# The PE program of a pipelined attention and soft-tree kernel in another order

## The chip, the cores and the metric

The kernel runs on one core of a Trainium2 chip. A core has five engines that run their own in-order programs and meet through semaphores: PE (TensorE, matmuls and transposes), ACT (ScalarE), DVE (VectorE), POOL (GpSimd) and SP (SyncE, which only issues DMAs here). The metric is the device time of one launch in microseconds, as the median of several runs. Three runs of the kernel before took 516.78, 517.07 and 519.6 us.

## The reference

The input x has 32 batches of 256 rows of 128 numbers, all float32. Per batch:

```
x = x + layernorm(attention(layernorm(x)))      # 16 heads of 8, causal, softmax
x = x + layernorm(tree(layernorm(x)))

tree(x):   q = x Wq^T;  gate = sigmoid(q routers^T)        # 255 nodes, 8 levels
           leaf_prob = product of gate or 1-gate on the path to each of 256 leaves
           return (leaf_prob leaf_values) Wout^T + bias
```

## The kernel before, in words

The 32 batches go through a software pipeline. The program of each engine is a list of steps, and each step has 12 slots (`SLOTS`). A job has a time, such as `J_RET = 86`: batch b does it in step b + 86 // 12, slot 86 % 12. So one step holds work of up to eight batches, each at another stage. `for st in steps(): for slot in range(SLOTS)` stands in the program of every engine, and within a slot each engine takes its jobs in the order in which they are written there. No planner orders them.

The stages of a batch, in order: LN1 (statistics on DVE, rstd on POOL, scaling on ACT into xn); XT, the transpose of xn on PE and its copy on ACT; QK, the projection to queries and keys (PE). Q and K are then split into three bf16 parts: ACT copies the high part (hi), DVE subtracts it (rest, `T_QK_REST`), ACT copies the middle part (`T_QK_MID`), DVE subtracts again (low, `T_QK_LOW`). SP writes the parts to DRAM (spill, L340) and reads them back stacked, in twelve DMAs (L360 and L363, `T_STACK`), into kd and qs. V is projected on PE (L913, tiles of 128x64) and copied on ACT.

Scores are made in ten units per batch. In one of ten slots of a step (all but 3 and 9) PE makes a unit: matmuls of 64x64 tiles in bf16 that write scores for the row maxima of one batch into `smax[n % 2]`, and, interleaved with them, scores with the maximum subtracted for another batch into `sexp[m % 2]`. DVE reduces the first to maxima, and ACT takes the exponential of the second (L612, 128x512, ten per step). Both have two PSUM banks: PE waits, before a unit, until DVE has read the unit before the last (`max_done`, L985) and until ACT has (`exp_done`, L992):

```
if m >= 2 or be.has(1):
    pe.wait_ge(exp_done, be.count(UNITS, m - 1))
```

The ten maxima of a batch are split into three bf16 parts on DVE (L766 to L773, `T_MSPLIT`), transposed on PE (M, L920), copied on ACT (mrows), and put into qs by two DMAs of SP (L347, `T_MROWS`). PV0 to PV3 multiply the exponentials by V in tiles of 128x32 in f32 (L1017). Then ACT copies the sum (oraw, `T_ORAW`), PE transposes it (O), DVE divides (onorm), and there follow OT, Y (output projection), LN2, the first sum x1 (POOL, L428), X1T, Z (gates, with tanh on ACT, L583), the tree's products on DVE (L682, L686), LPT (transposes of the leaf probabilities), RET (L972, L973: leaf values), LN4, the second sum on POOL (L442) and the store (L368).

The jobs of PE outside the score units and PV are called misc jobs. They write the three banks `misc[slot % 3]`, and each first waits for the reader of the job that had the bank before. In the program before, the misc job of a slot stands ahead of the slot's unit, and PV behind it. By slot, PE's step is:

```
0: X1T, unit    1: unit            2: RET, unit, PV0   3: Z
4: O, unit      5: M, unit, PV1    6: OT, unit         7: V, unit
8: Y, unit, PV2 9: XT             10: LPT, unit       11: QK, unit, PV3
```

On ACT the readers of the misc jobs stand in each slot ahead of the exponential, and `rest` on DVE ahead of the slot's maxima.

Of the kernel before, what the change touches and what calls it, by code (L numbers as in the profile page):

```python
# [33 lines left out]
ALU = mybir.AluOpType  # L34
# [39 lines left out]
T_ORAW = 60  # L74
# [15 lines left out]
assert len({t % SLOTS for t in MISC_JOBS}) == len(MISC_JOBS)  # L90

# [69 lines left out]
def sandwich_kernel(nc, x, w_qkv, w_o, Wq, routers, leaf_keys, leaf_values, Wout_w, Wout_b, out):  # L161
# [3 lines left out]
    with ExitStack() as ctx:  # L165
# [280 lines left out]
        def _(act):  # L446
# [45 lines left out]
            for st in steps():  # L492
                for slot in range(SLOTS):
# [16 lines left out]
                    b = st.batch(slot, J_QK)  # L510
                    if b:
                        act.wait_ge(qk_ps, b.count(1, 1))
                        if b.has(2):
                            act.wait_ge(spilled[b.two], b.turns_of(2, 16, 2))
                        copy(parts[b.two][:, 0::3, :], misc[slot % MISC_BANKS][:, :].rearrange("p (a n) -> p a n", a=2)
                             ).then_inc(hi_ready, 1)
                    b = st.batch(slot, T_QK_MID)
                    if b:
                        act.wait_ge(rest_ready, b.count(1, 1))
                        copy(parts[b.two][:, 1::3, :], rest[b.two][:, :, :]).then_inc(mid_ready, 1)  # L520
# [4 lines left out]
                    b = st.batch(slot, J_V)  # L525
                    if b:
                        act.wait_ge(v_ps, b.count(1, 1))
                        if b.has(4):
                            act.wait_ge(pv_ps, b.count(4, -12))
                        else:  # L530
                            act.wait_ge(buffers_set, 1)
                        for ab in range(2):
                            rows = slice(64 - 64 * ab, 128 - 64 * ab)
                            last = copy(vaug[b.four][rows, :, :, 16 * ab:16 * ab + DK],
                                        misc[slot % MISC_BANKS][rows, 0:256].rearrange("p (s h d) -> p s h d", s=STRIPS, d=DK))
                        last.then_inc(v_ready, 1)
                    b = st.batch(slot, J_M)
                    if b:
                        act.wait_ge(m_ps, b.count(1, 1))
                        if b.has(2):  # L540
                            act.wait_ge(mrows_in[b.two], b.turns_of(2, 32, 2))
                        copy(mrows[b.two][:, :], m_view(slot)).then_inc(mrows_ready, 1)
                    b = st.batch(slot, T_ORAW)
                    if b:
                        act.wait_ge(pv_ps, b.count(4, 4))
                        if b.has(2):
                            act.wait_ge(o_ps, b.count(1, -1))
                        copy(oraw[b.two][:, :], pvps[:, :]).then_inc(oraw_ready, 1)
# [44 lines left out]
                    b = st.batch(slot, J_RET)  # L593
                    if b:
                        act.wait_ge(ret_ps, b.count(1, 1))
                        mean_squares(3, b, misc[slot % MISC_BANKS])
                        copy(ret[b.two][:, :, :].rearrange("p t n -> p (t n)"), misc[slot % MISC_BANKS][:, 0:256]
                             ).then_inc(ret_ready, 1)
                    b = st.batch(slot, T_LN4_NORM)
                    if b:  # L600
                        act.wait_ge(rstd_step[3], b.count(2, 2))
                        if b.has(2):
                            act.wait_ge(out_ready, b.count(1, -1))
                        act.wait_ge(ret_ready, b.count(1, 1))
                        scale_rows(3, b, retn[b.two], ret[b.two], retn_ready)
                    for n in range(UNITS):
                        b = st.batch(slot, T_EXP + UNIT_SLOT[n])
                        if b:
                            act.wait_ge(sexp_ps, b.count(UNITS, n + 1))
                            if b.has(2):  # L610
                                act.wait_ge(pv_ps, b.count(4, -8 + 2 * (n // GROUP_UNITS) + 2))
                            nc.scalar.activation(probs[b.two][:, n, :], sexp[n % 2][:, :], ACT.Exp,  # L612
                                                 scale=float(DK) ** -0.5).then_inc(exp_done, 1)

        @block.vector
        def _(dve):
# [73 lines left out]
            for st in steps():  # L690
                for slot in range(SLOTS):
# [4 lines left out]
                    b = st.batch(slot, T_QK_REST)  # L696
                    if b:

                        dve.wait_ge(hi_ready, b.count(1, 1))
                        if b.has(2):  # L700
                            dve.wait_ge(lo_ready, b.count(1, -1))
                        nc.vector.tensor_tensor(rest[b.two][:, :, :],
                                                misc[J_QK % MISC_BANKS][:, :].rearrange("p (a n) -> p a n", a=2),
                                                parts[b.two][:, 0::3, :], ALU.subtract).then_inc(rest_ready, 1)
# [50 lines left out]

                    b = st.batch(slot, T_LN1_STATS)
# [36 lines left out]
        def _(pe):  # L793
# [82 lines left out]

            for st in steps():
                for slot in range(SLOTS):
                    bank = misc[slot % MISC_BANKS]
# [4 lines left out]
                    if any(st.batch(slot, t) for t in MISC_JOBS):  # L884

                        for before in range(slot - MISC_BANKS, slot - SLOTS - 1, -MISC_BANKS):
                            t = next((t for t in MISC_JOBS if (t - before) % SLOTS == 0), None)
                            b = t and st.batch(before, t)
                            if b:
                                read, per, plus = misc_read[t]  # L890
                                pe.wait_ge(read, b.count(per, plus))
                                break

                    b = st.batch(slot, J_XT)
                    if b:
                        pe.wait_ge(xn_ready, b.count(2, 2))
                        for t in range(2):
                            last = nc.tensor.transpose(bank[:, 128 * t:128 * t + 128], xn[b.two][:, t, :], ident[:, :])  # L898
                        last.then_inc(xT_ps, 1)
                    b = st.batch(slot, J_QK)  # L900
                    if b:
                        if not b.has(1):
                            pe.wait_ge(wqkv_copied, 3)
                        pe.wait_ge(xT_ready, b.count(1, 1))
                        for j in range(2):
                            last = mm(bank[:, 256 * j:256 * j + 256], wqk[:, j, :], xT[b.two][:, :], True, True)
                        last.then_inc(qk_ps, 1)
                    b = st.batch(slot, J_V)
                    if b:
                        pe.wait_ge(xT_ready, b.count(1, 1))  # L910
                        for strip in range(STRIPS):
                            for ab in range(2):
                                last = mm(bank[64 - 64 * ab:128 - 64 * ab, STRIP * strip:STRIP * strip + STRIP],  # L913
                                          xT[b.two][:, STRIP * strip:STRIP * strip + STRIP],
# [134 lines left out]
```

## Time and profile before

| | |
|---|---|
| median of three runs | 517.07 us |
| profiled execution, its own time | 515.97 us |
| its span, first to last instruction | 514.2 us |
| mean granted TensorE clock | 0.964 |
| busy: PE, DVE, ACT, POOL | 466.1, 417.5, 428.3, 182.7 us |

An engine is busy while an instruction of it runs. Matmuls and ACT's instructions overlap their followers a little, so the start-to-start time of two instructions is what one of them costs the engine. In the profile an f32 matmul stands as two records, for two passes over the same operands.

### The profile page before, as it was taken

Reading aid. Unit: us, or ns where it says so; the run is one execution under the profiler, and the core shown is the slowest. Engines: PE = TensorE matmul, PEld = TensorE weight load, DVE = VectorE, ACT = ScalarE, POOL = GpSimd, SP = SyncE. Lnnn points to the kernel's source line nnn. Section 1 sums busy time; section 2 is a strip of 40 time slices with the busy share of each in tenths; the row PEclk is TensorE's granted clock in tenths of the full one; section 3 lists DMA queues with packets and bytes.
Section 4 is the critical chain, followed back from the end, with each engine's and each line's share of the span. In section 5 each row is a group of like instructions: output and inputs, shape, how many; then the busy total and the mean of one; then the engine's idle time right before and its main releaser. Section 6 shows DMA issues by size and latency. Waiting matters only on the chain.

```text
span 514.2 us, 23649 instructions
## 1 busy us (share of the span) xinstructions
PE 466.1 (91%) x9075; PEld 326.2 (63%) x9075; DVE 417.5 (81%) x1468; ACT 428.3 (83%) x1226; POOL 182.7 (36%) x402
## 2 busy tenths in 40 slices
PE   3468889999999999999999999999999999989952
PEld 2345556767676677767667776766677676666641
DVE  2576778899999998898888999999899999876432
ACT  2324788999999999999999999999999999978852
POOL 7100022443344433434434433444334343223341
PEclk9976899999999999999999999999999999999976
DMA  2243333333433333333333343334443343310000
GB/s 82 88 118 105 98 103 103 99 107 100 113 107 113 116 116 99 100 116 109 108 112 114 108 109 105 111 108 116 118 113 92 105 104 106 96 44 15 12 11 20
DMA packets 59586, 49.11 MB, mean 96 GB/s; under 512 B 11090, under 2 KB 53330, under 8 KB 59474
## 3 DMA queue, kind: packets, MB, share of 16 engines
q1 hardware_dynamic: 58480, 47.14, 31.6%
q8 instruction: 72, 1.18, 1.0%
q10 hardware_dynamic: 994, 0.46, 0.3%
q14 instruction: 40, 0.33, 0.2%
HBM read 30.02 MB, written 16.78 MB: 91 GB/s over the span
## 4 chain that ended last, share of the span: by engine, by line
PE 57%; SPq 14%; DVE 7%; issue 7%; ACT 6%; DMA 5%; POOL 3%; ACTq 1%; POOLq 0%; DVEq 0%
PE misc L795 20%; PE smax L795 14%; PE pvps L795 10%; SPq L360 6%; SPq L363 6%; DMA qs<-spill 5%; PE sexp L795 4%; PE misc L936 2%; PE misc L898 2%; SPq L347 1%; PE misc L952 1%; POOL rstd L402 1%; PE misc L928 1%; PE misc L965 1%; ACT probs L612 1%
## 5 line engine op out<-in xcount | busy, mean ns | idle before, releaser
L612 ACT ACTIVATE probs<-sexp 128x512 f32<-128x512 f32 x320 | 189.6, 597 | 5.4 <-PE sexp L795 4.7
L795 PE MATMUL smax<-kd,qs 48*64 48x256 bf16 (+3 forms) x2048 | 126.3, 234 | 0.0
L795 PE MATMUL sexp<-qs,kd 51*64 51x256 bf16 (+3 forms) x2048 | 124.3, 231 | 0.0
L795 PE MATMUL smax<-mask,identb 64*64 64x256 bf16 (+1 forms) x640 | 88.9, 275 | 12.7 <-DMA qs<-spill 8.8
L740 DVE TENSOR_REDUCE mx<-smax 128x2 f32<-128x512 f32 x128 | 87.6, 687 | 15.7 <-PE smax L795 14.4
L795 PE MATMUL pvps<-probs,vaug 128*32 128x256 f32 (+3 forms) x2048 | 96.7, 307 | 0.0
L402 POOL TENSOR_TENSOR rstd<-vare,neghalf 128x2 f32<-128x2 f32 x128 | 89.1, 696 | 10.0
L795 PE MATMUL sexp<-identb,mask 64*64 64x256 bf16 (+1 forms) x640 | 87.9, 271 | 0.0
L795 PEld LDWEIGHTS smax<-kd,qs 48*64 48x64 bf16 x2048 | 87.6, 109 | 0.4
L795 PEld LDWEIGHTS sexp<-qs,kd 51*64 51x64 bf16 x2048 | 86.5, 108 | 0.0
L745 DVE TENSOR_REDUCE mx<-smax 128x2 f32<-128x384 f32 x128 | 70.8, 553 | 8.0 <-PE smax L795 8.0
L795 PEld LDWEIGHTS smax<-mask,identb 64*64 64x64 bf16 x640 | 34.6, 105 | 60.1 <-DVE mx L740 14.8
L399 POOL TENSOR_TENSOR vare<-msq,eps 128x2 f32<-128x2 f32 x64 | 13.6, 212 | 152.5 <-ACT square L483 152.5
L795 PEld LDWEIGHTS pvps<-probs,vaug 128*32 128x32 f32 x2048 | 51.1, 109 | 23.1 <-issue 10.5
L399 POOL TENSOR_TENSOR vare<-mv,eps 128x2 f32<-128x2 f32 x64 | 12.6, 198 | 124.5 <-DVE mv L666 124.5
L682 DVE SCALAR_TENSOR_TENSOR tree<-u,tree 128x4 f32<-128x4 f32 (+2 forms) x192 | 42.9, 223 | 3.6
L752 DVE TENSOR_REDUCE mx<-smax 128x4 f32<-128x512 f32 x64 | 43.8, 684 | 1.9 <-PE smax L795 1.9
L583 ACT ACTIVATE u<-misc,rstd 128x256 f32<-128x256 f32 x64 | 26.9, 471 | 19.2 <-PE misc L795 19.2
L686 DVE SCALAR_TENSOR_TENSOR tree<-u,tree 128x4 f32<-128x4 f32 (+2 forms) x192 | 40.4, 211 | 0.0
L795 PE MATMUL misc<-xT,wqk 128*128 128x256 f32 x128 | 38.4, 426 | 2.0 <-ACT xT L448 2.0
L483 ACT ACTIVATE square<-misc 128x128 f32<-128x128 f32 x128 | 33.9, 275 | 5.9 <-PE misc L795 5.8
L500 ACT ACTIVATE xn<-xin,nmr,rstd 128x128 f32<-128x128 f32 x64 | 28.1, 494 | 12.3 <-POOL nmr L409 12.3
(110 smaller groups left out, 989.2 us busy)
## 6 DMA issues: line engine op xcount, KB each, us to landing
spill<-parts SPq DMA_DIRECT2D x32, 384.0 KB, 2.9
kd<-spill SPq DMA_DIRECT2D x64, 96.0 KB
qs<-spill SPq DMA_DIRECT2D x64, 96.0 KB
xin<-in_L_attn_x_dram SPq DMA_DIRECT2D x32, 128.0 KB, 2.6
kd<-spill SPq DMA_DIRECT2D x64, 64.0 KB
qs<-spill SPq DMA_DIRECT2D x64, 64.0 KB
out_dram<-outb SPq DMA_DIRECT2D x32, 128.0 KB, 2.0
kd<-spill SPq DMA_DIRECT2D x64, 32.0 KB
```

The costliest lines, as they stand in the source:

```text
L360: sp.dma_start(kd[b.four][rows, :, :].rearrange("p h t -> p (h t)"), rows_of[ab, :, 3 + part:4 + part, :].broadcast_to([DK, n, PAIRS * 256 ...
L363: sp.dma_start(qs[b.four][rows, :, :].rearrange("p h t -> p (h t)"), rows_of[ab, :, 0:n, :]).then_inc(stacked[b.four], 16)
L402: nc.gpsimd.tensor_tensor(rstd[k][two][:, :], vare[k][two][:, :], neghalf[:, :], ALU.pow).then_inc(step, 1)
L483: nc.scalar.activation(square[:, k // 2, b.two, t, :], src[:, 128 * t:128 * t + 128], ACT.Square, scale=float(D) ** -0.5, accum_out=msq[k] ...
L500: nc.scalar.activation(xn[b.two][:, t, :], xin[b.eight][:, t, :], ACT.Identity, bias=nmr[b.two][:, t:t + 1], scale=rstd[0][b.two][:, t:t + ...
L612: nc.scalar.activation(probs[b.two][:, n, :], sexp[n % 2][:, :], ACT.Exp, scale=float(DK) ** -0.5).then_inc(exp_done, 1)
L682: nc.vector.scalar_tensor_tensor(out=L[:, :, 2 * n:4 * n:2], in0=U[:, :, n - 1:2 * n - 1], scalar=1.0, in1=L[:, :, n:2 * n], op0=ALU.subtr ...
L686: nc.vector.scalar_tensor_tensor(out=dst, in0=U[:, :, n - 1:2 * n - 1], scalar=1.0, in1=L[:, :, n:2 * n], op0=ALU.add, op1=ALU.mult).then_ ...
L740: nc.vector.tensor_reduce(mx[b.two][:, first:first + 2, 3], S.rearrange("p (h t) -> p h t", h=2), AX_X, ALU.max).then_inc(max_done, 1)
L745: nc.vector.tensor_reduce(mx[b.two][:, first:first + 2, 2], S.rearrange("p (h t) -> p h t", h=2)[:, :, 0:192], AX_X, ALU.max)
L752: nc.vector.tensor_reduce(mx[b.two][:, first:first + 4, 1], S.rearrange("p (h t) -> p h t", h=4), AX_X, ALU.max).then_inc(max_done, 1)
L795: return nc.tensor.matmul(dst, lhsT, rhs, start=start, stop=stop, skip_group_check=True)
```

## The change

PE's misc jobs get a place in their slot. Three stay in other places than ahead of the unit: V stands between the unit and PV (MIDDLE), RET and QK behind PV (END), and M is made one slot earlier, behind O and ahead of the unit of slot 4 (AHEAD). PE's step is then:

```
0: X1T, unit    1: unit            2: unit, PV0, RET   3: Z
4: O, M, unit   5: unit, PV1       6: OT, unit         7: unit, V
8: Y, unit, PV2 9: XT             10: LPT, unit       11: unit, PV3, QK
```

The readers follow: on ACT the mid copy, V's copy, oraw, hi and RET's reads stand behind the slot's exponential, and M's copy ahead of that of slot 4; on DVE `rest` stands behind the slot's maxima. oraw is copied at time 59 rather than 60, the scaling of LN4 and the second sum come at 89 rather than 88, and the store at 91 rather than 90, which in slot 7 of SP's program puts it behind the stack reads (`T_STACK` is 19).

```diff
-T_ORAW = 60
+T_ORAW = 59
-T_LN4_STATS, T_LN4_NORM, T_OUT, T_STORE = 86, 88, 88, 90
+T_LN4_STATS, T_LN4_NORM, T_OUT, T_STORE = 86, 89, 89, 91
+AHEAD, FRONT, MIDDLE, END = range(4)
+PLACE = {J_M: AHEAD, J_V: MIDDLE, J_RET: END, J_QK: END}
+def placed(st, slot, job, place):
+    return st.batch(slot, job) if PLACE.get(job, FRONT) == place else None
...
 @block.scalar, in each slot: LN1_NORM, XT, OT, Y, LN2_NORM, X1T, Z, LPT, LN4_NORM, then
+                    b = st.batch(slot + 1, J_M) if slot + 1 < SLOTS else None
+                    if b:
+                        act.wait_ge(m_ps, b.count(1, 1))
+                        if b.has(2):
+                            act.wait_ge(mrows_in[b.two], b.turns_of(2, 32, 2))
+                        copy(mrows[b.two][:, :], m_view(slot + 1)).then_inc(mrows_ready, 1)
 then the exponentials, and behind them T_QK_MID, J_V, T_ORAW, J_QK, J_RET
...
 @block.vector: T_QK_REST moves from ahead of the slot's maxima to behind them
...
 @block.tensor
+            def misc_jobs(st, slot, place):
+                bank = misc[slot % MISC_BANKS]
+                if any(placed(st, slot, t, place) for t in MISC_JOBS):
+                    for before in range(slot - MISC_BANKS, slot - SLOTS - 1, -MISC_BANKS):
+                        t = next((t for t in MISC_JOBS if (t - before) % SLOTS == 0), None)
+                        b = t and st.batch(before, t)
+                        if b:
+                            read, per, plus = misc_read[t]
+                            pe.wait_ge(read, b.count(per, plus))
+                            break
...
             for st in steps():
                 for slot in range(SLOTS):
+                    misc_jobs(st, slot, FRONT)
+                    if slot + 1 < SLOTS:
+                        misc_jobs(st, slot + 1, AHEAD)
                     for n in range(UNITS):
...
+                    misc_jobs(st, slot, MIDDLE)
                     for j in range(4):
...
+                    misc_jobs(st, slot, END)
```

## Rows read from the trace of the kernel before

**Rows 1.** The page, part 1: busy us, share of the span, instructions.

```profile
PE 466.1 (91%) x9075; PEld 326.2 (63%) x9075; DVE 417.5 (81%) x1468; ACT 428.3 (83%) x1226; POOL 182.7 (36%) x402
```

**Rows 2.** Stretches: length, busy us (count) by engine; clock, DMA share, GB/s.

```profile
91.97:438.95 346.98, 344.21 (x7084) 241.50 (x7076) 316.75 (x1126) 327.57 (x952) 135.61 (x300) 1.00 0.38 108
...
438.95:478.43 39.48, 36.90 (x739) 25.78 (x731) 27.79 (x105) 33.37 (x100) 12.46 (x24) 1.00 0.16 45
...
299.35:313.03 13.68, 13.68 (x292) 9.63 (x284) 12.37 (x46) 12.98 (x40) 5.42 (x12) 1.00 0.40 111
313.03:327.39 14.36, 13.89 (x292) 9.71 (x284) 13.09 (x46) 13.44 (x41) 5.58 (x12) 1.00 0.37 109
```

**Rows 3.** PE in order of time: start, length of the merged row.

```profile
310.31 0.44 PE L952 MATMUL misc<-ident,x 128*128 128x128 f32 x2
310.68 0.30 PE L795 MATMUL smax<-mask,identb 64*64 64x256 bf16 x2
...
311.04 0.28 PE L795 MATMUL smax<-mask,identb 64*64 64x256 bf16 x2
...
311.48 0.49 PE L795 MATMUL misc<-lva,lpT 128*128 128x128 f32 x2
...
312.03 0.39 PE L795 MATMUL misc<-lva,lpT 128*128 128x128 f32 x2
312.25 0.39 PE L795 MATMUL misc<-lvb,lpT 128*128 128x128 f32 x2
312.57 0.30 PE L795 MATMUL smax<-mask,identb 64*64 64x256 bf16 x2
...
313.03 0.64 PE L795 MATMUL pvps<-probs,vaug 128*32 128x256 f32 x8
313.60 1.13 PE L795 MATMUL misc<-wg,x1T 128*128 128x256 f32 x4
314.56 0.49 PE L928 MATMUL misc<-ident,oraw 128*128 128x128 f32 x3
```

**Rows 4.** PE in order of time around V.

```profile
304.07 0.69 PE L795 MATMUL misc<-wT,xT 128*64 128x64 f32 x16
304.68 0.30 PE L795 MATMUL smax<-mask,identb 64*64 64x256 bf16 x2
```

**Rows 5.** ACT in order of time; in brackets idle time before and its releaser.

```profile
301.08 0.84 ACT L583 ACTIVATE u<-misc,rstd 128x256 f32<-128x256 f32 x2 [0.58 <-PE misc L795]
...
311.00 0.41 ACT L448 ACTIVATE x1T<-misc 128x256 f32<-128x256 f32 x1
311.29 0.61 ACT L612 ACTIVATE probs<-sexp 128x512 f32<-128x512 f32 x1
311.78 0.63 ACT L448 ACTIVATE parts<-rest 128x512 bf16<-128x512 f32 x1
```

**Rows 6.** DVE and POOL in order of time, in two steps.

```profile
298.97 0.68 DVE L708 TENSOR_TENSOR parts<-rest,parts 128x512 bf16<-128x512 f32 x1
...
303.38 0.16 DVE L686 SCALAR_TENSOR_TENSOR tree<-u,tree 128x8 f32<-128x8 f32 x1
303.46 0.69 DVE L740 TENSOR_REDUCE mx<-smax 128x2 f32<-128x512 f32 x1
...
387.18 0.73 DVE L686 SCALAR_TENSOR_TENSOR tree<-u,tree 128x8 f32<-128x8 f32 x1
...
303.37 0.77 POOL L442 TENSOR_TENSOR outb<-x,retn 128x256 f32<-128x256 f32 x1
...
387.16 0.73 POOL L442 TENSOR_TENSOR outb<-x,retn 128x256 f32<-128x256 f32 x1
```

**Rows 7.** Waits (total us, times, longest us), and SP in order of time.

```profile
PE smax L795 <- DMA qs<-spill: 8.8, 11, 3.5
...
PE misc L920 <- DVE mparts L773: 2.5, 3, 1.1
...
388.58 0.46 SPq L368 DMA_DIRECT2D out_dram<-outb  x1
```

More of the change, by code:

```diff
@@ L524, in _ @@
                         copy_fused()
[L525 to L548, printed above, removed]
                     b = st.batch(slot, J_OT)
@@ L592, in _ @@
                              ).then_inc(lpT_ready, 1)
[L593 to L598, printed above, removed]
                     b = st.batch(slot, T_LN4_NORM)
@@ L883, in _ @@
                         fuse_weights()
[L884 to L914, printed above, removed]
-                                          wT[:, W_V, 64 * ab:64 * ab + 64], True, True)
-                        last.then_inc(v_ps, 1)
@@ L948, in _ @@
-                    b = st.batch(slot, J_X1T)
-                    if b:
-                        pe.wait_ge(x1_ready, b.count(1, 1))
-                        for t in range(2):
-                            last = nc.tensor.transpose(bank[:, 128 * t:128 * t + 128], x1[b.four][:, t, :], ident[:, :])
-                        last.then_inc(x1T_ps, 1)
-                    b = st.batch(slot, J_Z)
-                    if b:
-                        pe.wait_ge(x1T_ready, b.count(1, 1))
-                        for t in range(2):
-                            last = mm(bank[:, GATES * t:GATES * t + GATES], x1T[b.two][:, 128 * t:128 * t + 128],
-                                      wg[:, :], True, True)
-                        last.then_inc(z_ps, 1)
@@ L961, in _ @@
-                    b = st.batch(slot, J_LPT)
-                    if b:
-                        pe.wait_ge(tree_step, b.count(TREE, TREE))
-                        for t in range(2):
-                            nc.tensor.transpose(bank[:, 256 * t:256 * t + 128], tree[b.two][:, t, HALF:2 * HALF], ident[:, :])
-                            last = nc.tensor.transpose(bank[:, 256 * t + 128:256 * t + 256], right[b.two][:, t, :], ident[:, :])
-                        last.then_inc(lpT_ps, 1)
-                    b = st.batch(slot, J_RET)
@@ L969, in _ @@
-                    if b:
-                        pe.wait_ge(lpT_ready, b.count(1, 1))
-                        for t in range(2):
-                            mm(bank[:, 128 * t:128 * t + 128], lpT[b.two][:, t, 0, :], lva[:, :], True, False)
-                            last = mm(bank[:, 128 * t:128 * t + 128], lpT[b.two][:, t, 1, :], lvb[:, :], False, True)
-                        last.then_inc(ret_ps, 1)
+                    misc_jobs(st, slot, FRONT)
+                    if slot + 1 < SLOTS:
+                        misc_jobs(st, slot + 1, AHEAD)
```

173 lines of the change are left out of this document (123 added, 50 removed).

## The prediction

> **What bounds the kernel now.** I read the page's busy shares first, then the stretches of the run, then one quiet step engine by engine in order of time, and last the table of waits.
>
> The shares name PE, with 91% of the span against ACT's 83% and DVE's 81% [rows 1]. That is an average. The stretches say more: in one step of the middle, 299.35 to 313.03, PE is busy for all 13.68 us, at the full granted clock (2.4 GHz), and ACT for 12.98 [rows 2]. So PE sets the step and ACT has about 5% in hand. The 25 steps from the PV0 of batch 3 (91.97) to that of batch 28 (438.95) take 346.98 us; 25 quiet ones would be 342.0. The other 5.0 us is in steps like 313.03 to 327.39, of 14.36.
>
> I call the score unit of slot 2 U2, its exponential on ACT exp 2, and so on. Start-to-start times of PE show what a change of kind costs. U0 to U1, same kind, is 0.36 us (310.68 to 311.04); U1, as long, but with RET behind it, is 0.44 (311.04 to 311.48). Two transfers of 128 columns of RET take 0.22 (312.03 to 312.25); the last two, with the change to U2, 0.32 [rows 3]. A change is 0.09 us.
>
> What the order is up against stands in the same step on ACT [rows 3, 5]. U2 starts at 312.57, so the one before it started at 298.89. Z's tanh starts at 301.08, 2.19 later, after the only long wait of ACT's step (0.58, for Z). From that tanh to the end of exp 0 (311.29 + 0.61 = 311.90) ACT goes without a pause, 10.82 us. U2 may not write its bank before exp 0 has read it. This ring is 2.19 + 10.82 = 13.01, and U2 starts 0.67 later than it must. That 0.67 is the whole reserve.
>
> **The change, part by part.**
>
> *PE's changes of kind.* By the program there are 22 per step before. After it I count: U2-PV0, PV0-RET, M-U4, U5-PV1, PV1-OT, OT-U6, U7-V, V-Y, Y-U8, U8-PV2, PV2-XT, LPT-U10, U11-PV3, PV3-QK, X1T-U0. That is 15 with V (tiles of 128x64) and Y (128x128) counted as different, and with O to M free. PV0 to Z is a change of tile alone, both groups being f32, and it costs: PV0 is two passes over 256 columns with four heads side by side, 0.44 at RET's pitch, and takes 0.57 (313.03 to 313.60). Z takes 0.96 to the next start for four transfers of 256 columns that come to 0.88, so matmuls behind another kind have about 0.1 of start as well [rows 3]. V to Y I therefore charge like the others: no row shows it, its ends are 0 and 0.09 per step; O to M, f32 to bf16 on the whole array, has the same ends and I take 0. The Trainium skill, "TensorEngine Tiling (Array Packing)", Key Properties, says that changing the tiling mode, not just the tile, drains the engine. By that rule V to Y costs too; if it doesn't, there are 14 changes and PE's program is 0.09 shorter. Saved: 7 x 0.09 = 0.63, Z's start 0.10, small starts and waits of X1T and U10 about 0.1: PE's program of a step falls from 13.68 to 12.8 or 12.9. Taken alone that is 25 x 0.8 = 20 us.
>
> *RET behind PV0, and its reader behind exp 2.* Here the gain goes. RET stood before U2, outside the ring; now U2, PV0, RET, Z stand in a row inside it. RET is 1.09 long (311.48 to 312.57) [rows 3], less the change to scores 1.00, less Z's start 0.10: Z reaches ACT 0.89 later after U2, at 3.08. ACT comes out of exp 2 at about 1.4 after U2, even at its latest (exp 0 must be over when U2 starts, and only exp 1, the mid copy and exp 2 are left, 3 x 0.5), waits for RET until 2.2, needs some 0.8 for its reads (an estimate: two squares, two accumulator reads and a copy, each shorter than an exp), and is at Z at 3.0, so Z's 3.08 decides. From Z's tanh to the end of exp 0 stands the same work as before in another order: retn, the ten less three exps, mrows, xn, oT, V, Y, xT, yn, lpT, hi, oraw, x1T. Ring: 3.08 + 10.82 + 0.03 for the semaphore = 13.93. It is longer than the old step by 0.25, and PE, with 12.8 of work, waits about 1 us in front of U2.
>
> *QK at the end of slot 11, its copies and differences after the slot's unit.* A second ring is as long. From the low part's subtraction (298.97) to the max of U5 (303.46) DVE goes without a pause, 4.49, and the max takes 0.69 [rows 6]. U7 needs it. PE from U7 (304.68) to X1T (310.31) is 5.63 [rows 3, 4]; V joins this (0.61), two changes leave it (0.19): 6.05 to the end of QK, 0.2 more until ACT can copy. Then hi 0.48 (taken like an exp), x1T 0.29, two exps 0.49 each and the mid copy's 0.63 [rows 5]: 2.38. Sum 4.49 + 0.69 + 6.05 + 0.2 + 2.38, and 0.1 for semaphores, is 13.9. The two rings meet at the hi copy, where by the same walk ACT waits 0 to 0.1. I take 13.97 for a quiet step; the ends are 13.93 (no such wait, V to Y free) and 14.25 (a wait of 0.1 each at hi, at M and at the onorm that OT needs). None can be below 13.93 unless ACT's 10.82 shrinks.
>
> *M between O and U4.* M waits for the four splits on DVE and for ret to have left its bank. RET's reads end 3.1 after U2; the splits, behind the mid copy (over at 1.1), the low part, U2's max and four short steps on DVE, I estimate at 3.3; PE is there at 3.3. So nothing, with no cover to spare. What is queued behind M on PE is all of U4. In the first steps the splits are late already (2.5 us in 3 waits [rows 7]), and there U4, which used to run during that wait, now stands behind it. I take +0.5 for the fill, ends -1 and +2.
>
> *oraw at 59, LN4's scaling, sum and store one slot later.* oraw was ACT's first of slot 0 and is its last but one of slot 11: the same place. The scaling of LN4 has rstd long before slot 5. These cost nothing.
>
> *Store behind the stack reads, mrows earlier.* SP issues spill, mrows, store and twelve reads in a row. The store's issue is 0.46 [rows 7]; it leaves the way of the reads, and mrows is copied before exp 4, not after it (0.48). With a longer step the reads land some 2 us before U4 instead of just in time. PE's waits on them are 8.8 us, of which one of 3.5 lies in the fill [rows 7]. I expect none in the middle: this is the 5.0 us of the long steps, which also holds what follows.
>
> *The sum on DVE and POOL.* In quiet steps the tree's product at 303.38 takes 0.16 and POOL's out sum starts at 303.37; at 387.18 the same product takes 0.73 and ends as POOL's 0.73 us sum from 387.16 ends [rows 6]. Two starts 0.01 us apart decide whether DVE loses 0.57. The Trainium skill, "GPSIMD Engine Reference", Key points, says that GpSimd's SBUF interfaces are shared with VectorE and contended by instructions with two SBUF inputs, which the product is; the trace agrees. In DVE's order of time eleven of the 25 steps have such a long product, nearly all just behind a late U4. It delays U7, hence exp 7, now inside the ring, by 0.4 to 0.6. The out sum moves to slot 5, but POOL still comes to it when the LN1 chain is over, so the two starts keep their distance. I take three or four hits for 25 steps: +1.7.
>
> **Sum, against the profiled execution.** Middle: 25 x 13.97 = 349.3 for 346.98, +2.3. Collisions +1.7. Fill +0.5. The steps from 438.95 to 478.43 (39.48 [rows 2]) have no xn (some 0.8) and no hi (0.5) in the ring, and the third no V (0.6): about 12.7, 12.7 and 12.0 at most, 37.4; as the second held the last stack wait, I take -2.3, ends -4 and 0. The tail after 478.43 is one batch's own latencies and stays. Together +2.2: span 514.2 becomes 516.4, and its time 515.97 becomes 518.2. The median of the runs shown is 517.07, 1.1 above that execution; I put the prediction between, at 518.5.
>
> **Rivals.**
>
> 1. *Forecast, the ACT ring at 13.9 to 14.1:* 515 to 521. Chance 0.50.
> 2. *PE stays the bound.* Nothing but a few hundredths waits in PE's quiet step, which speaks for it. Then the step falls to ACT's own 12.98 or so: 25 x 0.7 = 17 less, and 3 in the drain: 497 to 502. Against it: ACT's 10.82 without a gap and the two-bank rule. It needs Z at ACT within 2.5 us of U2, which PV0 and RET forbid. Chance 0.10.
> 3. *The edges give more.* Ring as forecast, no collisions, the drain at its lower end and the fill at -1: 2.3 - 4 - 1, 512 to 514.5. Chance 0.10.
> 4. *Slower, by the collision in every step.* If DVE's product falls a hundredth behind POOL's start in the new steady step, it loses 0.57 each time; it decides from the first step in which DVE waits at all between its LN1 statistics and that product. 25 x 0.5 = 12: 526 to 532. For it: 0.01 of distance. Against: in quiet steps the pattern repeats to a hundredth and DVE has 0.2 in hand at U4. Chance 0.15.
> 5. *Slower, by small waits adding up* at M, onorm and hi (step 14.15 to 14.25): 5 to 7 more, 521 to 526. Chance 0.15.
>
> A measurement of this kernel tells about 0.5%, 2.6 us, from no change. Rivals 2 and 3 are the faster cases, 0.20; 4 and 5 are slower, 0.30, and of the forecast's 0.50 about 0.12 lies above 519.7: 0.42 slower and 0.38 the same. The range leaves out rival 2 and the top of 4: 511 to 529. The likeliest case's own range is 515 to 521.
>
> **What would show it.** Right: PE waits of near 1 us per step before U2 for ACT's exp; ACT's one long wait (0.7 to 0.8) in front of the squares of ret, none or 0.1 at Z; steps of 13.9 to 14.1; PE's program without waits at 12.8; no stack waits after the fill; U7's V followed by Y with 0.15 rather than 0.06 after V's last transfer. Wrong: steps under 13.6, or PE busy without waits, which would fell the ring; a product of 0.7 us in each step would be rival 4.

## The result, and the profile after

The changed kernel took 529.53 us (median of 4 runs, 528.49 to 531.9). The kernel before took 517.85 beside it. The ratio is 1.024, with a 95% interval of 1.019 to 1.028: slower by 12 us, where 518.5 had been forecast and 529 was the end of the range. The profiled execution took 529.51 with a span of 527.7, against 515.97 and 514.2.

The page of the kernel after, busy time by engine and the chain that ended last:

```profile
PE 456.3 (86%) x9075; PEld 334.7 (63%) x9075; DVE 416.0 (79%) x1468; ACT 434.9 (82%) x1226; POOL 183.1 (35%) x402
...
PE 48%; DVE 30%; issue 10%; ACT 8%; POOL 2%; ACTq 1%; DVEq 0%; POOLq 0%
```

PE's busy time fell by 9.8 us [rows 1], so the fewer changes of kind did save. But DVE now holds 30% of the chain that ended last, where it held 7% before (PE 48%, before 57%).

Stretches of the kernel after, in the columns of [rows 2]: the fill, 25 steps from the PV0 of batch 3 to that of batch 28, the drain, and one quiet step.

```profile
51.11:95.28 44.17, 36.62 (x843) 25.69 (x833) 33.77 (x103) 33.95 (x80) 8.93 (x22) 0.92 0.34 99
95.28:451.79 356.51, 332.38 (x7081) 246.10 (x7076) 313.55 (x1127) 332.91 (x950) 136.33 (x300) 1.00 0.36 105
451.79:491.58 39.79, 35.77 (x736) 25.68 (x732) 29.85 (x108) 34.18 (x98) 12.46 (x24) 1.00 0.16 45
309.37:323.60 14.23, 13.28 (x289) 9.83 (x283) 12.52 (x47) 13.30 (x38) 5.45 (x12) 1.00 0.38 107
```

The first row starts where the first PV0 of the kernel before stood, at 51.11. From there to the PV0 of batch 3 it is 44.17, where before took 40.86 (to 91.97): 1.7 of the 3.3 lie before the first PV0, at 52.82 now, and 1.6 in three steps. The same 25 steps took 356.51, 9.5 more than in [rows 2], and the drain 39.79, 0.3 more. With 0.3 in the tail that is the 13.5 us of span, but for rounding. PE is busy 13.28 of the 14.23 us of a quiet step, at the full granted clock; before, its step was 13.68 and all of it busy [rows 2].

The table of waits of the kernel after (total us, times, longest us):

```profile
ACT square L490 <- PE misc L802: 23.1, 33, 2.2
...
DVE mx L743 <- PE smax L802: 17.3, 33, 2.0
PE smax L802 <- DVE mx L746: 17.0, 32, 0.6
...
PE misc L939 <- DVE onorm L787: 8.3, 29, 1.2
PE misc L923 <- DVE mparts L780: 7.7, 4, 2.7
...
PE smax L802 <- DMA qs<-spill: 2.6, 1, 2.6
```

ACT waits in front of the squares of ret, as forecast. PE waits about once a step before U2, but for a max of DVE (U0's) and not for ACT's exponential, as had been forecast; DVE waits about as often for a unit of PE, and M (L923) has 7.7 us of waits where [rows 7] had 2.5. The stack waits are gone but for one.

One quiet step, DVE in order of time (start, length, operation; in brackets idle time before and its releaser):

```profile
310.11 0.69 DVE L706 TENSOR_TENSOR parts<-rest,parts 128x512 bf16<-128x512 f32 x1
...
314.54 0.15 DVE L693 SCALAR_TENSOR_TENSOR tree<-u,tree 128x8 f32<-128x8 f32 x1
314.62 0.68 DVE L738 TENSOR_REDUCE mx<-smax 128x2 f32<-128x512 f32 x1
...
322.29 0.56 DVE L743 TENSOR_REDUCE mx<-smax 128x2 f32<-128x384 f32 x1 [0.31 <-PE smax L802]
...
322.96 0.68 DVE L760 TENSOR_TENSOR rest<-misc,parts 128x512 f32<-128x512 f32 x1
...
324.34 0.69 DVE L706 TENSOR_TENSOR parts<-rest,parts 128x512 bf16<-128x512 f32 x1
```

PE in the same step:

```profile
314.38 0.41 PE L939 MATMUL misc<-ident,onorm 128*128 128x128 f32 x2 [0.24 <-DVE onorm L787]
...
315.35 0.30 PE L802 MATMUL smax<-mask,identb 64*64 64x256 bf16 x2
...
315.81 0.69 PE L802 MATMUL misc<-wT,xT 128*64 128x64 f32 x16
316.43 0.71 PE L802 MATMUL misc<-woc,oT 128*128 128x128 f32 x4
...
320.37 1.13 PE L802 MATMUL misc<-xT,wqk 128*128 128x256 f32 x4
321.34 0.38 PE L955 MATMUL misc<-ident,x 128*128 128x128 f32 x2
321.65 0.30 PE L802 MATMUL smax<-mask,identb 64*64 64x256 bf16 x2
```

ACT in the same step:

```profile
311.13 0.28 ACT L490 ACTIVATE square<-misc 128x128 f32<-128x128 f32 x1 [0.57 <-PE misc L802]
...
312.00 0.84 ACT L555 ACTIVATE u<-misc,rstd 128x256 f32<-128x256 f32 x2
...
313.15 0.60 ACT L584 ACTIVATE probs<-sexp 128x512 f32<-128x512 f32 x1 [0.15 <-PE sexp L802]
...
323.68 0.63 ACT L455 ACTIVATE parts<-rest 128x512 bf16<-128x512 f32 x1
```

The closed path of the step can be walked through these three views. The low part starts on DVE at 310.11, and DVE goes without a pause to the max of U5 (314.62). PE starts U7 when that is over (315.35, 5.24 after the low part). PE goes without a pause through V, Y and QK to U0 (321.65, 6.30 later). DVE reads U0's maxima from 322.29 (0.64), then does rest at 322.96 (0.67), ACT copies the middle part at 323.68 (0.72), and the next low part starts at 324.34 (0.66). 5.24 + 6.30 + 0.64 + 0.67 + 0.72 + 0.66 = 14.23, the step. I call such a closed path a ring and this one the QK ring below; the prediction's second ring was nearly this one, but left U0's maxima out.

### The profile page after: what moved, and what is told of

Read it like the earlier page. It is cut to its first block, busy times and chain, and to the rows that moved or that the text cites. A ratio compares the mean times of both kernels' runs of the same rounds, so it can differ in the third digit from the quotient of the medians.

```text
span 527.7 us, 23649 instructions
## 1 busy us (share of the span) xinstructions
PE 456.3 (86%) x9075; PEld 334.7 (63%) x9075; DVE 416.0 (79%) x1468; ACT 434.9 (82%) x1226; POOL 183.1 (35%) x402
## 4 chain that ended last, share of the span: by engine, by line
PE 48%; DVE 30%; issue 10%; ACT 8%; POOL 2%; ACTq 1%; DVEq 0%; POOLq 0%
PE misc L802 17%; PE smax L802 13%; PE pvps L802 8%; DVE mx L738 7%; ACT parts L455 4%; DVE mx L750 4%; PE sexp L802 3%; DVE rest L760 3%; PE misc L901 2%; DVE onorm L787 2%; DVE mx L746 2%; DVE tree L693 2%; DVE stats L667 1%; DVE mv L673 1%; PE misc L955 1%
## 5 line engine op out<-in xcount | busy, mean ns | idle before, releaser
L584 ACT ACTIVATE probs<-sexp 128x512 f32<-128x512 f32 x320 | 180.3, 599 | 8.1 <-PE sexp L802 4.8
L802 PE MATMUL smax<-kd,qs 48*64 48x256 bf16 (+3 forms) x2048 | 122.1, 237 | 0.0
L802 PE MATMUL sexp<-qs,kd 51*64 51x256 bf16 (+3 forms) x2048 | 118.7, 233 | 0.0
L802 PEld LDWEIGHTS smax<-kd,qs 48*64 48x64 bf16 x2048 | 88.9, 111 | 0.7
L802 PEld LDWEIGHTS pvps<-probs,vaug 128*32 128x32 f32 x2048 | 51.4, 110 | 23.4 <-issue 12.9
L689 DVE SCALAR_TENSOR_TENSOR tree<-u,tree 128x4 f32<-128x4 f32 (+2 forms) x192 | 41.6, 217 | 3.6
L802 PE MATMUL misc<-xT,wqk 128*128 128x256 f32 x128 | 39.9, 438 | 1.1 <-ACT xT L455 1.1
L693 DVE SCALAR_TENSOR_TENSOR tree<-u,tree 128x4 f32<-128x4 f32 (+2 forms) x192 | 37.6, 196 | 0.0
L746 DVE TENSOR_REDUCE mx<-smax 128x2 f32<-128x128 f32 x128 | 36.0, 281 | 0.0
```

The source lines that it names most:

```text
L689: nc.vector.scalar_tensor_tensor(out=L[:, :, 2 * n:4 * n:2], in0=U[:, :, n - 1:2 * n - 1], scalar=1.0, in1=L[:, :, n:2 * n], op0=ALU.subtr ...
L693: nc.vector.scalar_tensor_tensor(out=dst, in0=U[:, :, n - 1:2 * n - 1], scalar=1.0, in1=L[:, :, n:2 * n], op0=ALU.add, op1=ALU.mult).then_ ...
L746: nc.vector.tensor_reduce(mx[b.two][:, first:first + 2, 0], S.rearrange("p (h t) -> p h t", h=2)[:, :, 192:256], AX_X, ALU.max).then_inc(m ...
L802: return nc.tensor.matmul(dst, lhsT, rhs, start=start, stop=stop, skip_group_check=True)
```

## The experiments

The kernels stand in the order in which they ran; the baseline of the ratios is the kernel before on the same chip. "Step" is the distance of two PV0 in the middle. "Product" is the tree's product of [rows 6] (128x8), 0.16 alone and 0.70 to 0.73 where it meets POOL's second sum.

**RET back in front of U2** (e1), in the changed kernel:

```diff
-PLACE = {J_M: AHEAD, J_V: MIDDLE, J_RET: END, J_QK: END}
+PLACE = {J_M: AHEAD, J_V: MIDDLE, J_QK: END}
 @block.scalar: RET's reads go back ahead of the exponential
```

> The changed kernel, with RET again in front of U2 on PE and its reads again in front of exp 2 on ACT; all else as changed. Theory A (the QK ring binds: low part, U5's max, U7, PE to QK, X1T, U0, U0's max, rest, mid copy, low part, 14.23 us in the trace of the changed kernel): RET is not on it, the step stays at 14.2 and the time at 528 to 530. Theory B (the forecast's ring over RET and Z binds, U2 to exp 0): Z comes 0.9 earlier, the step falls to 13.3 to 13.7 and the time to 510 to 518.

Measured: 556.12 us (ratio 1.077, 1.070 to 1.083), step 15.29. Neither theory had it. RET at the head of slot 2 takes the bank that QK had at the end of slot 11. It must wait until `rest` has read it, and `rest` now stands behind U0's max. The wait for it, in this kernel:

```profile
PE misc L802 <- DVE rest L760: 30.4, 26, 1.2
```

That is one wait of about 1.2 in each step, on PE, in front of U2: a third link between QK's place and the step. It also has the long product in every step.

**QK, hi, rest and mid back in front** (e2):

```diff
-PLACE = {J_M: AHEAD, J_V: MIDDLE, J_RET: END, J_QK: END}
+PLACE = {J_M: AHEAD, J_V: MIDDLE, J_RET: END}
 @block.scalar: hi and mid ahead of the exponential; @block.vector: rest ahead of the maxima
```

> The changed kernel, with QK again in front of U11, hi in front of exp 11, rest in front of U0's max and the mid copy in front of exp 1; RET stays behind PV0. Theory A (QK ring): it is cut, what is left is the RET ring, 3.09 to Z's tanh and 10.82 more, 13.93 to 14.0 per step: 521 to 524. Theory B (RET ring alone gave 14.23): no change, 528 to 530.

Measured: 539.24 us (1.045, 1.039 to 1.052), step 14.77, with a long product in 25 of 25 steps. DVE and POOL of this kernel, in order of time:

```profile
318.80 0.70 DVE L693 SCALAR_TENSOR_TENSOR tree<-u,tree 128x8 f32<-128x8 f32 x1
...
318.75 0.74 POOL L449 TENSOR_TENSOR outb<-x,retn 128x256 f32<-128x256 f32 x1
```

The product starts 0.05 after POOL's sum and ends with it (319.50 and 319.49). In the kernel after it takes 0.15 (at 314.54 above). So undoing a part brought in another cost, and the run doesn't show the ring by itself.

**Both back** (e3, the edits of e1 and e2 together):

> The changed kernel with both RET and QK and their readers back in their old places; left of the change are M behind O, V behind U7, oraw at 59, LN4 one slot later and the store behind the stack reads. Rings (A or B): both are cut, PE is the bound again with 3 changes of kind fewer than before, 13.68 - 0.28 = 13.4 per step, and with the stack waits gone 25 x 0.5 = 12 us less than the kernel before: 504 to 509. Rival C (each of the moves costs, the slower V or the M wait as well): 515 or more.

Measured: 522.94 us (1.013, 1.006 to 1.019), steps of 13.77 and, with the long product, of 14.35. Taking RET and QK back together gives 6.6 of the 12 us, although the long product has come into more than half of the steps.

**rest alone ahead of U0's max** (e4), the rest of the change kept:

```diff
 @block.vector, in each slot
+    rest (T_QK_REST)
     maxima of the slot's unit
-    rest (T_QK_REST)
```

> The changed kernel with one move undone: rest on DVE again in front of U0's max. Theory A with both rings: rest then starts when hi is out, 0.6 before, but U0's max stands behind it and U2 waits for that max, so the RET ring gains the hi-rest-max stretch: about 14.6 to 14.9 per step, 538 to 547. Theory D (rest's place behind the max is by itself what makes the step long, and nothing hangs on U0's max): 13.95, 521 to 524.

Measured: 547.1 us (1.060, 1.053 to 1.068), step 14.97 with a product of 0.70 in each. `rest` and U0's max can't both come first: with `rest` first, the max and with it U2 is late, 1.93 after U0 (315.95 to 317.88) where the kernel after has 1.45 (321.65 to 323.10). Theory A's 14.6 to 14.9 had not counted the product; no run parts the two.

**The store and the sum alone** (f1), in the kernel before:

```diff
-T_LN4_STATS, T_LN4_NORM, T_OUT, T_STORE = 86, 88, 88, 90
+T_LN4_STATS, T_LN4_NORM, T_OUT, T_STORE = 86, 89, 89, 91
```

> The kernel before with only the times of LN4's scaling and sum (89) and of the store (91) changed, so that the store stands behind the stack reads. Theory: the reads leave 0.5 earlier and PE's waits on them in the middle (5.3 us in ten waits, and most of the late tree products behind them) go; 25 steps fall from 347 to 342 to 344: 513 to 516. Rival: the reads are limited by the spill's landing or by the DMA queues, nothing changes: 517 to 518.

Measured: 512.9 us (0.989, 0.983 to 0.994), 13.83 in all but two of the 25 steps (14.16 and 14.34), no long product. This part of the change is a gain, though its quiet step is longer than the 13.68 of the kernel before; h4 below shows why.

**The second sum kept off the product** (f2 is e2, f3 is e3, each with):

```diff
 @block.gpsimd, second sum
     pool.wait_ge(retn_ready, b.count(2, 2))
+    if b.least + 1 < BATCHES:
+        pool.wait_ge(tree_step, b.count(TREE, TREE + 6))
```

> The first series' kernel with QK in front, whose step was 14.77 with a tree product of 0.70 instead of 0.15 in each of 25 steps. Added: POOL's second sum also waits until DVE has made the products of the tree's level 2 (one wait, the next batch's tree_step). Theory C (the product waits out POOL's sum, and this lies on the ring): the products are 0.16 again and the step falls by 0.5 to 0.6 to 14.2, time 524 to 527. Rival (the long product is a symptom, the ring is another): products short, step stays at 14.7.

> The first series' kernel with RET and QK in front, whose steps were 13.77 (ten) or 14.35 (fifteen, with the long product). Added: the same wait of POOL's sum. Theory C: all steps 13.77, the middle falls by 15 x 0.58 = 9: 513 to 515. Rival: the sum, started later, meets another product (level 3) and the steps stay mixed: 520 to 524.

Measured: f2 526.34 us (1.014, 1.008 to 1.020), step 14.23, so 0.54 per step less than e2; f3 513.84 (0.991, 0.988 to 0.994), 13.77 in all but one of the 25 steps, where e3 had 14.35 in its long ones. The collision is worth 0.54 to 0.58 per step in these two kernels. f3 is 15.7 us below the changed kernel.

But f2 without it is still 14.23. PE of this kernel, U7 and the next U0:

```profile
313.18 0.30 PE L804 MATMUL smax<-mask,identb 64*64 64x256 bf16 x2
...
319.75 0.30 PE L804 MATMUL smax<-mask,identb 64*64 64x256 bf16 x2
```

RET is in a ring of this length: from U2 to Z's tanh 3.08 (306.98 to 310.06), over DVE's tree operations and U5's max to U7 3.12, from U7 to U0 6.57, and from U0 over its max to U2 1.45, together 14.22. In the kernel after, U7 to U0 is 6.30, as QK stands at the end of the slot. With 6.30 this ring would be 14.0, which is worked out and not measured.

**All that seemed good together** (f4): in the kernel before, the store and LN4 of f1, M one slot ahead as in the change, and the later sum of f2.

> The kernel before with three parts: the store behind the stack reads (as in f1), M made behind O and copied ahead of exp 4, and POOL's sum behind the products of level 2. QK, RET and V and their readers stay where they were. Theory: PE has two changes of kind fewer, 13.68 - 0.19 = 13.5, of which the wait for onorm in front of OT may take back up to 0.15; no stack waits and no long products: 25 x 13.5 to 13.65 = 338 to 341 for 347, time 508 to 513. Rival: M ahead of U4 puts DVE's U4 max and onorm as late as it spares on PE: 13.7 per step, no gain over the store alone.

Measured: 512.09 us (511.63 to 512.42; 0.987, 0.982 to 0.992), 13.73 in all but two of the 25 steps (13.81 and 13.76). It has the lowest time, 17 us below the changed kernel, but f1's interval overlaps with its own. The time is within the theory's, the step is not: PE's OT waits 0.25 for onorm in each (PV1 to OT is 1.11, and 0.86 before), where up to 0.15 was expected, and this is the rival's 13.7. A step of it, in the columns of [rows 2]:

```profile
299.43:313.16 13.73, 13.44 (x291) 9.70 (x284) 12.57 (x46) 13.03 (x41) 5.40 (x12) 1.00 0.42 121
```

**V and its copy back in front of U7** (g1), in the changed kernel (`J_V` taken out of PLACE):

> The changed kernel with V again in front of U7 and its copy in front of exp 7. Theory A (QK ring of 14.23: it holds PE from U7 to U0, V among it): it loses V's 0.61 less a change or two, 13.7, and the RET ring, 13.95 to 14.1, binds instead: 520 to 526, or up to 538 if the long tree product comes with the new alignment. Theory B (14.23 is the RET ring, U2 to Z to the exps on ACT, in which V's copy stays): no change, 528 to 530.

Measured: 524.85 us (1.013, 1.005 to 1.021), step 14.07, theory A's number. But the QK ring didn't fall to 13.7. PE of this kernel:

```profile
309.94 0.41 PE L939 MATMUL misc<-ident,onorm 128*128 128x128 f32 x2 [0.23 <-DVE onorm L787]
...
310.74 0.69 PE L802 MATMUL misc<-wT,xT 128*64 128x64 f32 x16
...
316.75 0.38 PE L955 MATMUL misc<-ident,x 128*128 128x128 f32 x2
```

The QK ring is 14.07 long too, as it now enters PE one job earlier, at OT. DVE's row reaches onorm before it reaches U5's max, PE's OT waits for onorm (0.23), and from OT PE goes without a pause to U0. The stretch from U7 to U0 is 0.6 shorter without V (5.70 for 6.30), but the one from OT to U7 is 0.45 longer with it (309.94 to 311.36 is 1.42; in the kernel after 314.38 to 315.35 is 0.97, of which 0.17 is the wait for U5's max). So V's way back gives 0.15 in all: 14.23 becomes 14.08.

The forecast's ring over RET and ACT closes in this step as well. U2's scores for `sexp`, which must wait for exp 0, stand behind its scores for `smax`. In order of time (the 0.63 of the exponential is that of exp 0 alone):

```profile
304.63 0.30 PE L802 MATMUL sexp<-identb,mask 64*64 64x256 bf16 x2
...
307.72 0.84 ACT L567 ACTIVATE u<-misc,rstd 128x256 f32<-128x256 f32 x2
...
318.02 0.63 ACT L596 ACTIVATE probs<-sexp 128x512 f32<-128x512 f32 x1
...
318.51 0.30 PE L802 MATMUL smax<-mask,identb 64*64 64x256 bf16 x2 [0.54 <-DVE mx L746]
318.70 0.30 PE L802 MATMUL sexp<-identb,mask 64*64 64x256 bf16 x2
```

From U2's `sexp` to Z's tanh it is 3.09, from the tanh to the end of exp 0 (318.65) 10.93 without a pause on ACT, and 0.05 later U2 writes `sexp` again: 14.07. So theory A was right in this ring, and wrong in that the QK ring would be shorter.

**The store alone** (g2: T_STORE 91, LN4 and the sum stay at 88) **and with M ahead** (g4):

> The kernel before with one number changed: the store at 91, not 90; LN4's scaling and sum stay at 88. Theory: the stack waits of the middle go as in f1, and the long products that stood behind a late U4 with them: step 13.68 to 13.83, time 511 to 515. Rival: what helped in f1 was LN4 one slot later, this one stays at 516 to 518.

> The kernel before with the store at 91 and M behind O, its copy ahead of exp 4; LN4 stays at 88 and POOL's sum waits for nothing new. Theory: mrows reaches qs earlier, so that U10's wait on it goes, two changes of kind fewer: 13.5 to 13.73 per step, 507 to 512; the long product may come in some steps and give 3 to 10 back.

Measured: g2 514.01 us (0.993, 0.989 to 0.996), g4 515.89 (0.995, 0.991 to 0.999). Both have steps of 13.7, and of 13.99 with a long product (8 of 25 in g2, 13 in g4). In these two the collision costs 0.31 instead of 0.54. M ahead gives nothing here, and g4 missed its 507 to 512.

**RET alone behind U2 and PV0** (g3), in the kernel before:

```diff
 @block.tensor, in each slot
-    RET
     unit
     PV
+    RET
 @block.scalar: RET's reads behind the exponential
```

> The kernel before with one part of the change: RET behind PV0 and its reads behind exp 2. Two changes of kind fewer, 0.19, and Z's start 0.1. Theory (RET ring): Z and its tanh come 0.89 later after U2, DVE's first tree step and the maxima of U4 and U5 behind it wait for the tanh, and PE's U7 for them: 13.9 to 14.2 per step, 521 to 529 (530 to 535 with the long product in most steps). Rival: PE's own program, 13.4: 508 to 512.

Measured: 530.41 us (1.023, 1.016 to 1.029), step 14.40, a long product in 25 of 25. This part alone costs as much as the whole change, with the product's collision in it. ACT of this kernel:

```profile
311.19 0.28 ACT L483 ACTIVATE square<-misc 128x128 f32<-128x128 f32 x1 [0.97 <-PE misc L795]
...
312.06 0.84 ACT L583 ACTIVATE u<-misc,rstd 128x256 f32<-128x256 f32 x2
```

DVE of this kernel:

```profile
312.50 0.36 DVE L718 RECIPROCAL rden<-misc 128x32 f32<-128x32 f32 x1 [0.15 <-PE misc L928]
312.93 0.17 DVE L676 TENSOR_SCALAR tree<-u 128x2 f32<-128x2 f32 x1
...
314.35 0.70 DVE L686 SCALAR_TENSOR_TENSOR tree<-u,tree 128x8 f32<-128x8 f32 x1
314.98 0.68 DVE L740 TENSOR_REDUCE mx<-smax 128x2 f32<-128x512 f32 x1
```

ACT's row of exponentials, the way that was forecast, is not the longest here. Z's tanh ends at 312.90, and DVE's first tree operation (312.93), which stands ahead of the maxima of U4 and U5, starts then. From there DVE has no pause, and U7 (315.71) starts when U5's max is over (315.66); its wait is 0.06.

Open then was which ring sets the step of the kernel after: the QK ring, or RET's, in which M's wait for the splits put U4 0.15 late for exp 4 (ACT's row at 313.15 above). Four more runs went there.

**RET alone, with the later sum** (h1, g3 and the diff of f2):

> The kernel before with RET and its reads behind slot 2's unit, and POOL's second sum held back behind the tree's second product. RET alone gave a step of 14.40 with a product of 0.70 us in all 25 steps. Theory A: the product takes 0.57 of it and RET's ring the rest, so the step is 13.83, or up to 14.05 as the next level's product meets the sum instead (0.2 more): 515 to 521 us. Theory B: the ring alone is 14.4 and the product stands beside it: 528 to 532 us.

Measured: 526.61 us (1.017, 1.010 to 1.023), step 14.24: between the two theories. DVE of this kernel, then PE's U2, U0 and U2:

```profile
310.69 0.16 DVE L688 SCALAR_TENSOR_TENSOR tree<-u,tree 128x8 f32<-128x8 f32 x1
310.77 0.69 DVE L742 TENSOR_REDUCE mx<-smax 128x2 f32<-128x512 f32 x1
311.37 0.38 DVE L684 SCALAR_TENSOR_TENSOR tree<-u,tree 128x16 f32<-128x16 f32 x1
```

```profile
305.31 0.30 PE L797 MATMUL smax<-mask,identb 64*64 64x256 bf16 x2 [0.58 <-DVE mx L750]
...
318.09 0.30 PE L797 MATMUL smax<-mask,identb 64*64 64x256 bf16 x2
...
319.54 0.30 PE L797 MATMUL smax<-mask,identb 64*64 64x256 bf16 x2 [0.58 <-DVE mx L750]
```

The product of 8 is short, but the sum meets the product of 16, which takes 0.38, where it takes 0.16 in the kernel after. This costs nothing: it stands behind U5's max, U7 doesn't wait here, and f3, f4 and h4 have it in every step, f3 with the same 13.77 as the steps of e3 without it.

What holds the step is U0's max. PE goes from U2 to U0 with no wait in the profile (12.78), and U2 starts 1.45 after U0, when U0's max is over: 14.23. In the kernel before RET stood between U1 and U2 and covered that max; U0 to U2 was 1.89 and U2 to U0 11.79 [rows 3]. Behind PV0 it covers nothing. DVE's row, which comes from POOL's first sum over `rest` to that max, is as long to a hundredth. So RET's move costs 0.56 per step (14.24 for 13.68) without the long product.

**M back at the head of slot 5** (h2), in the changed kernel (`J_M` out of PLACE):

> The changed kernel with M back at the head of slot 5, its copy there too. Theory A: the ring of QK, X1T, U0's max, rest and mid (14.23) sets the step and RET's ring (14.20, of which 0.25 is M's wait for the splits) only stands beside it; so the step stays at 14.2 in the middle, the first three steps give back at most 1.5, and the time is 527 to 530 us. Theory B: M's wait is what lengthened the step; it falls to 13.95 to 14.0: 520 to 524 us.

Measured: 530.1 us (1.023, 1.017 to 1.028), step 14.24. M's wait set nothing; theory A stands on the step. The time is not lower than the changed kernel's. The first three steps gave back only 0.9 (41.56 for 42.46), and most of that was lost again in the middle, which has two steps of 14.9 where the kernel after has one.

**M and V back** (h3):

> The changed kernel with M back at the head of slot 5 and V and its copy back ahead of slot 7's unit. V back alone gave 14.07. Theory A: both rings are shortened now, QK's by V (to some 13.5) and RET's by M's wait (0.25, to 13.95 and less 0.1 for what V gave it): a step of 13.8 to 13.95, 516 to 521 us, if no long product returns; with one in each step 0.55 more. Theory B: M's place has no part in it: 14.07 as with V back alone, 523 to 526 us.

Measured: 523.41 us (1.011, 1.005 to 1.017), step 14.08, which is theory B's: V back alone had 14.07, and M adds nothing. OT waits only 0.02 here, and the ring over RET and ACT closes again: U2's scores for `sexp` start 0.05 after exp 0 is over. So M has no part in that ring. It and the QK ring over OT are as long as each other in g1 and h3, and no run parts them.

**The later sum with the store and LN4, M not moved** (h4):

> The kernel before with LN4's scaling and the second sum at 89, the store at 91, and the second sum held back behind the tree's second product; M stays where it was. Theory A: M one slot ahead gave nothing (store alone and store with M had the same steps), so this is as fast as the version with it: steps of 13.7 to 13.75, 511 to 513 us. Theory B: M ahead matters, since mrows then land before U10: without it U10 waits 0.1 to 0.15 per step as with the store and the sum at 89 alone (13.83), 512.5 to 515 us.

Measured: 513.6 us (0.992, 0.989 to 0.995), step 13.83 as in f1, so theory B's number. Its reason was wrong: no unit waits for a DMA in these steps. ACT of this kernel:

```profile
300.73 0.84 ACT L585 ACTIVATE u<-misc,rstd 128x256 f32<-128x256 f32 x2 [0.60 <-PE misc L797]
301.61 0.60 ACT L614 ACTIVATE probs<-sexp 128x512 f32<-128x512 f32 x1
...
307.35 0.38 ACT L450 ACTIVATE xT<-misc 128x256 f32<-128x256 f32 x1
```

With LN4's scaling one slot later nothing stands between the tanh and exp 4, and U4's scores aren't ready: exp 4 starts 0.88 after the tanh, where the scaling of the kernel before starts 0.73 after it (301.81). xT is copied 6.62 after the tanh, where before has 6.48 (307.56 less 301.08), and QK starts at 307.88, when that copy is over. In f4 M's copy stands in that gap, 0.73 after the tanh. M's place is worth 0.10 per step there, through ACT and not through the DMA.

## Why the prediction was wrong, step by step

**The step that failed is the second ring's sum, 13.9.** It took 2.38 for hi, x1T, exp 0, exp 1 and mid, all on ACT, as the way from QK to the low part. The mid copy also needs `rest`, and the change puts `rest` behind U0's max, and U0 stands behind X1T on PE. From U7 it is 6.30 to U0, and 0.64 + 0.67 + 0.72 + 0.66 = 2.69 to the low part: 8.99, where the sum had 6.05 + 0.2 + 2.38 + 0.1 = 8.73 and the front part was 5.24 against 5.18. The two differences are 0.26 and 0.06, and 13.91 becomes 14.23. The step taken was 13.97; 0.26 more, 25 times, is 6.5 us. The diff said that `rest` moves behind the maxima, and the part on QK names it, but never walked DVE's side. The ring is shown in the trace, each link without a pause, and h2 keeps it and its 14.24.

**The first ring, 13.93, was right in its links and 0.14 short, and not the only one over RET.** In the kernel after Z's tanh comes 3.08 after U2's first scores for `sexp` (312.00 less 308.92), 3.08 forecast, and ACT's one long wait is 0.57 in front of the squares (0.7 to 0.8 forecast). From the tanh to the end of exp 0 g1 has 10.93 (10.82 forecast), and 0.05 to U2: 14.07. In the kernel after this ring holds 0.15 of wait at exp 4 besides and is as long as the step, but h2 shows that M, which was behind that wait, had no part in the step.

Behind the tanh I followed ACT alone. RET's delay also passes to DVE's tree operations, to U5's max and to U7 (f2, g3). And RET had covered U0's max, for which U2 must wait; the walk has U2 wait for exp 0 alone (h1). So undoing QK alone gave nothing per step: f2 has 14.23, and e2 14.77 with the long product. Rings of 14.0 to 14.2 stand side by side, and both moves must go (f3, 13.77). How long the step would be with QK's ring open and nothing else changed, no run shows, since QK back in front also lengthens PE's way from U7 to U0 by 0.27.

**PE's changes of kind: right.** PE busy in a quiet step is 13.28, but that holds overlapped records. Start to start, PE's waits in it are 0.73 before U2, 0.24 before OT, 0.20 before M, 0.17 before U7 and 0.04 before PV0; an estimate of PE's program from these is 14.23 less 1.38, 12.85, and 12.8 to 12.9 was forecast. No step was that short, as PE waits in each. V to Y cost what was charged: V's 16 transfers take 0.62 to Y's first (315.81 to 316.43), as they took 0.61 to a unit [rows 4]. The Trainium skill's rule on the tiling mode ("TensorEngine Tiling (Array Packing)", Key Properties) holds there too. O to M is free: in f4 O takes 0.44 to M's start, and before it took 0.53 to a unit.

**M ahead: the fill was mis-sized.** In a quiet step M starts 0.20 later than O by itself would let it (0.64 from O to M, 0.44 in f4), where nothing was forecast; h2 shows that the step doesn't hang on it. The waits of M in which PE sat idle are 7.7 us in 4, up to 2.7. The fill up to batch 3 is 3.3 longer (44.17 against 40.86), 0.5 forecast with +2 as the upper end. The part of it in the three full steps is 1.6, of which h2, without M ahead, gave back 0.9. The rest, 1.7 before the first PV0, no run took apart.

**The store behind the reads: right,** and larger than booked. The stack waits are one of 2.6; f1 and g2 gain 4 to 5 us by it in the kernel before. In the changed kernel the longer rings use this up.

**The collisions: fewer than forecast in the middle, none spared in the drain.** One in 25 steps (three or four forecast), so rival 4 was not what happened, and that the time lies in its 526 to 532 is chance. Its mechanism is real, though: the same product is long in all 25 steps of e1, e2, e4 and g3, and the later sum took 0.54 off e2. Of the 1.7 booked, about 1.2 wasn't needed. The reading behind it was wrong too: of the 25 steps of the middle before, eight have a long product (first at 109.78, last at 429.07), not eleven, which counts the three behind them.

**The drain: wrong.** 39.79 instead of 37.2 (39.48 less 2.3). Its first two steps are 13.91 and 13.82, not 12.7. The long product came back in both (0.70 at 456.83, 0.73 at 470.54), which can be some 1.1 of the 2.6; f4, which has none, has 13.01 in both. What holds the rest no run took apart.

**The ledger.** Middle +9.5 (forecast +4.0, collisions among it), fill +3.3 (+0.5), drain +0.3 (-2.3), tail +0.3 (0): +13.5 instead of +2.2. Rival 5, small waits that add up to 14.15 to 14.25 per step, is nearest in number, and put 521 to 526. Its three places were not the cause: h2 shows that M had no part, onorm's wait is on the ring only once V stands ahead of U7 (g1), and ACT has no wait at hi.

## What to carry to other kernels

When a producer is moved behind other work on its engine, write down the closed path through every engine that reads it, not only through the one that was waiting before: here ACT's side gave 13.9 and DVE's gave 14.2. Ask as well what the producer covered in its old place: RET's 1.09 had hidden the wait for U0's max. A second ring of nearly equal length hides what the first one costs, so undo the parts together as well as singly before a part is called harmless. An order that saves 0.8 us of PE per step is worth nothing if it adds 1.1 us of PE work between two steps of a ring that has 0.67 to spare.

## What the runs showed of the hardware

A DVE product of two inputs in SBUF with 8 or 16 elements per row, which takes 0.15 to 0.18 alone, is held while POOL adds two 128x256 f32 tensors (0.72 to 0.77). In the 18 traces all 309 such products that start 0.03 to 0.59 behind the add end 0.01 to 0.05 after it: those 0.05 or 0.06 behind it take 0.70 (e2, g3), those 0.38 behind it 0.38 (h1). None that starts with the add or up to 0.12 ahead of it is held, and of the 101 that start 0.01 or 0.02 behind it 42 are. The Trainium skill, "GPSIMD Engine Reference", Key points, has the shared SBUF interfaces; the traces agree.

What it costs depends on where the product stands: 0.31 per step in g2 and g4 (13.99 against 13.68), 0.54 to 0.58 where it lies ahead of the max that PE waits for (e2, e3), and nothing where it lies behind that max (f3, 13.77 as the quiet steps of e3).

A change between f32 tiles of 128x64 and 128x128 costs PE time of its own: from V's last transfer to Y's first it is 0.15, where V's transfers follow each other in 0.05 to 0.06.
